# Moving the copy of packed codes out of PSUM on ScalarE, in a four-layer graph kernel with a sparse 8192-node adjacency

**Profiler page.** How to read it: one execution, slowest core, us unless ns; L and a number is a source line. 1 busy time by engine, 2 the same in 40 slices (tenths; PEclk the granted TensorE clock), 3 DMA queues, 4 the chain that set the end, 5 groups by cost and what they waited for, 6 DMA issues and landing times.

```text
span 5382.4 us, 58686 instructions
## 1 busy us (share of the span) xinstructions
PE 2557.9 (48%) x14293; PEld 1748.2 (32%) x14293; DVE 3253.1 (60%) x8631; ACT 2498.9 (46%) x5219; POOL 3299.9 (61%) x3427
## 2 busy tenths in 40 slices
PE   3433343069888864777777398888800000000000
PEld 1111111036666652555555266665600000000000
DVE  5888888378888866898898476666621121212221
ACT  6666665057777754767666177666600000000000
POOL 0000000577777767777777677777767777777776
PEclk7666666579988985888888689989955555555555
DMA  8888885354444435444443454444432222222222
GB/s 343 327 326 339 325 328 227 102 137 137 126 126 130 129 98 138 111 110 113 109 111 97 112 135 130 126 128 129 114 58 58 58 60 59 60 60 60 61 61 55
DMA packets 412484, 741.60 MB, mean 138 GB/s; under 512 B 100518, under 2 KB 339370, under 8 KB 404019
## 3 DMA queue, kind: packets, MB, share of 16 engines
q1 hardware_dynamic: 255220, 452.32, 24.3%
q0 software_dynamic: 110912, 239.54, 18.6%
q10 hardware_dynamic: 46088, 46.68, 2.5%
HBM read 622.41 MB, written 115.80 MB: 137 GB/s over the span
## 4 chain that ended last, share of the span: by engine, by line
POOL 51%; issue 25%; DVE 12%; PE 6%; ACT 3%; DMA 2%; DVEq 0%; ACTq 0%; SPq 0%; POOLq 0%
POOL region L905 27%; POOL region L955 19%; PE banks L1295 3%; POOL table L898 3%; PE banks L1283 1%; POOL out L949 1%; POOL sorted_records L878 1%; DVE found L1363 1%; DVE left_or_z L1368 1%; DVE agg L1582 1%; PE banks L1268 1%; PE banks L1267 1%; DMA new<-x 1%; DVE lst L1442 1%; DVE ids L1447 1%
## 5 line engine op out<-in xcount | busy, mean ns | idle before, releaser
L905 POOL DMA_INDIRECT region<-table,region x1991 | 1932.2, 970 | 615.5 <-issue 604.4
L955 POOL DMA_INDIRECT region<-table,region x1073 | 1022.0, 952 | 328.7 <-issue 326.6
L1295 PE MATMUL banks<-region,eq_or_turned 128*128 128x128 f32 x7168 | 1077.0, 306 | 161.1 <-ACT eq_or_turned L1144 159.8
L1295 PEld LDWEIGHTS banks<-region,eq_or_turned 128*128 128x128 f32 x7168 | 966.4, 214 | 288.2 <-ACT eq_or_turned L1144 264.0
L1736 DVE TENSOR_REDUCE agg<-region 128x128 f32<-128x2176 f32 (+15 forms) x64 | 265.6, 4150 | 1153.6 <-DMA region<-table,region 1153.6
L1655 DVE CUSTOM_DVE_ANT_0 region<-banks,region 128x512 f32<-128x512 f32 x896 | 605.1, 684 | 164.8 <-ACT region L1115 163.0
L1144 ACT ACTIVATE eq_or_turned<-banks 128x512 f32<-128x512 f32 x896 | 503.7, 592 | 413.3 <-PE banks L1283 410.5
L878 POOL DMA_INDIRECT sorted_records<-region,rank_u x64 | 63.8, 997 | 988.7 <-DVE rank_u L1499 969.5
L1193 ACT ACTIVATE region<-row 128x128 f32<-128x128 f32 x64 | 19.8, 309 | 1394.7 <-DMA row<-kept 1394.7
L1115 ACT ACTIVATE region<-banks 128x512 f32<-128x512 f32 x896 | 531.6, 599 | 214.3 <-PE banks L1268 208.4
L1283 PE MATMUL banks<-ident,region 128*128 128x128 f32 x3584 | 564.5, 299 | 26.9 <-DVE region L1679 25.8
(11 more groups left out here) (184 smaller groups left out, 3282.7 us busy)
## 6 DMA issues: line engine op xcount, KB each, us to landing
region<-adj SPq DMA_DIRECT2D x64, 4096.0 KB, 12.6
region<-masks SPq DMA_DIRECT2D x576, 128.0 KB
region<-table,region POOLq DMA_INDIRECT x3064, 2.5
masks<-region SPq DMA_DIRECT2D x320, 128.0 KB
kept<-new ACTq DMA_DIRECT2D x192, 130.0 KB
row<-kept SPq DMA_DIRECT2D x192, 130.0 KB, 2.1
codes<-row ACTq DMA_DIRECT2D x64, 256.0 KB, 7.5
region<-table SPq DMA_DIRECT2D x3, 4224.0 KB, 22.5
```

Source lines behind the costliest of these rows:

```text
L905: nc.gpsimd.indirect_dma_start(gath[x_.g][:, k, :], None, table[x_.l], bass.IndirectOffsetOnAxis(idx_all[:, x_.n, k:k + 1], 0)).then_inc(g ...
L955: nc.gpsimd.indirect_dma_start(gath_last[n % 2][:, k, :], None, table[3], bass.IndirectOffsetOnAxis(idx_all[:, n, k:k + 1], 0)).then_inc(g ...
L1295: last = nc.tensor.matmul(acc_ps, w_eT[:, q % 2, j * P:(j + 1) * P], w_h[:, 4 * c + j, 0:F], start=(c == 0 and j == 0), stop=(c == QUADS - ...
```

**Old kernel.**

| | us |
|---|---|
| median of 3 runs | 5385.07 (5381.29 to 5387.67) |
| the profiled execution | 5384.49 |
| its span | 5382.4 |
| busy over the span: POOL, DVE, PE, ACT | 3299.9, 3253.1, 2557.9, 2498.9 |
| the first stage, to DVE's last work on the lists | about 950 |

**Reference program.**

```python
# layers 0 to 2: attention over the neighbours (layer 1 also drops small shares)
h = jnp.maximum(_layernorm(x), 0.0)
e = leaky_relu((h @ W @ a1)[:, None] + (h @ W @ a2)[None, :])
x = x + elu(softmax(where(adj > 0, e, NEG), axis=1) @ (h @ W))
# layer 3: maximum over the neighbours
h = jnp.maximum(_layernorm(x), 0.0)
x = x + max over neighbours of h
```

**Modification.**

`keep_codes(t - 1, 1 - b)` is called right behind `make_mask(t, b)` and no longer at the end of the iteration. All else is as it was. The last tile's copy stands behind the loop in both.

```diff
                         make_mask(t, b)
+                        if b or first:
+                            keep_codes(t - 1, 1 - b)
                         if not (b and last == PAIRS):
                             node_act_rstd(act, 1 - b, t + 1)
                         features(t, b)
...
                             for c in range(2):
                                 keep_list(2 * (i - 2) + c, c)
-                        if b or first:
-                            keep_codes(t - 1, 1 - b)
             keep_codes(T - 1, 1)
```

**Outcome.** Change in run time: -0.77%.

| | before | after |
|---|---|---|
| median | 5384.41 us (4 runs, 5381.29 to 5387.67) | 5342.49 us (4 runs, 5340.56 to 5350.6) |
| profiled execution, span | 5384.49, 5382.4 | 5350.6, 5348.5 |
| start of DVE's scan (L1493), right behind the first stage | 955.0 | 915.5 |

The ratio is 0.9923, 95% interval 0.9911 to 0.9935: 42 us faster, where 54 were forecast; 5342 lies in the range. The profiled execution is the slowest of its four. Its first stage ended 39.5 us sooner, and from the scan on it took 5348.5 - 915.5 = 4433.0 us against 4427.4 before. The gain is therefore all in the stage of the change, as expected.

The account below looks back on a forecast made before the run. DVE's once-per-pair wait for ACT's copy of the codes was taken to bound the first stage; pairs falling from 28.27 to 26.5 us give 29 x 1.77 + 0.6 + 2.2 = 54.1, so 5385.1 - 54.1 = 5331 us, range 5307 to 5355.

Parts of the forecast that it names:

- Step 1: Odd tile's copy, moved behind the even tile's mask, fills ACT's idling; DVE's wait goes, 2.42 us per pair.
- Step 2: Even tile's copy, moved behind the odd tile's mask: PE ends its codes in time, 1.2 us of cover.
- Step 3: Loop of block, x tile, statistics, mask: 52.90 us for two pairs, 26.45 each; DVE waits about 0.6 for x.
- rival E: Slower: codes transfers beside blocks stretch their landing past 16.2 us; at 17.5, 20 us lost, 5405; chance 0.05.
- Step 4: ACT's copies wait for the previous codes transfer, landing about 1.0 after the block; loop 25.9 us per pair, DVE unhurt.
- theory T: Forecast for blocks in two halves: codes transfers land after 6 to 9 us, ACT's waits for them below 10.
- Step 5: Number of pairs: 31 carry the wait; 29 give 1.77 us each, first 0.6, last 2.2, sum 54.1.
- B: First stage: x tile isn't late, DVE's own 25.85 us per pair counts; gain 75, 5310; chance 0.14.
- C: First stage: code slot or crowded DMA engines set the pace, 27.3 us per pair; gain 31, 5354; chance 0.19.
- D: First stage is bound by its transfers, which need 28.3 us per pair; nothing moves, 5385; chance 0.06.

Follow-up runs that it names:

- early x: Changed kernel with each x tile loaded once, straight into the sorted records, ahead of the adjacency block instead of behind it: 5309.41 us, ratio 0.9862 to before.
- the fastest kernel: Changed kernel with the x tile for the statistics loaded from GpSimd's queue, no longer from SP's queue behind the block: 5291.05 us, ratio 0.9826.

**Why the prediction was right or wrong.**

**Step 1, right.** The wait of 72.7 us is gone. That it hangs on the odd tile's copy alone is shown by the two halves: with only that copy early 50 us are gained, with only the other none. The wait, 2.42 as counted in this step, times 31 is 75, what the change and early x gain together.

**Step 2, right in its bound, not in what it is worth.** PE was in time but once: between 100 and 900 us ACT waited for it at L999 one time, 1.3 us. But I took the move of the even tile's copy as neutral, and it costs 9 us. By the rows the two orders differ in how DVE's wait for x falls, up to 2.8 in some pairs or about 0.74 in each, and in the landing of the x tile. In the loop's terms it is 0.6 us of two pairs from the block's issue to DVE's statistics, 14.11 against 13.51. The even tile's copy brings its codes transfer right behind the odd tile's block, and in the kernels where it does (changed, only the even copy early) the even tiles' blocks land later, 13.4 and 13.2 us in the mean against 12.7 before and 12.9 with only the odd copy early. Why is open.

**Step 3, the mechanism right, one term too small.** The wait for x came, 30.1 us where 10 to 30 were named, though in 18 pairs of the stretch and not in some 30, and taking the x tile out of the loop gives back all of it. ACT's idling before L445 did not fall below 2.5 in every pair: it is 107.3 us in 42 waits, up to 5.1. The sum was 14.40 + 7.46 + 13.1 + 17.94 = 52.90 for two pairs. From the timeline after, with a = 513.94 the end of mv one pair before the rows above: to the even mask 528.09, 14.15; to the block's issue, 7.46; to DVE's statistics, 549.84 - 535.55 = 14.29; and 17.9 to mv of the pair after. That is 53.8, the two-pair distance in the trace. The missed term is "block to landing 12.6, x 0.5 more", 13.1 where it measured 14.3 here and 14.11 in the mean of 23 pairs; the other three terms came within 0.3. This block took 13.8 us to its landing, and the even tiles' blocks 13.4 in the mean, where they had taken 12.7 before. The median of all blocks rose only from 12.6 to 12.7, since the odd tiles' blocks stayed as they were; the longest went from 13.5 to 14.5. The prediction carried the landing of the old order over to the new one; its rival E had the lengthening, and the forecast put it at nothing. That the block ahead was still under way does not explain it, as it was so before too. The 0.41 us a pair over the forecast, times 29, are 12 us, about the whole distance from 5331 to 5342. The range holds the result; its lower end, 26.35 a pair, leaves out the 0.05 for semaphores, and 5328 belongs to 26.40.

**Step 4, the wait right, its reason wrong.** Codes landed after 12.1 us in the median, ACT waited 41 us for them from 0 to 960 us, 1.1 in a case, and DVE was unhurt; without that wait 1.6 us are gained, no more than the spread. But I held that a completion waits for an engine's earlier writes from any queue, by which it would land with its block whatever its queue or size. The x tile from GpSimd's queue landed 2.7 us ahead of its block, and halved packets of the block brought the codes in 2 us sooner. The Trainium skill's other sentence in that section (DMA: Bandwidth & Descriptors, Queues, rings and completion order) is that an engine takes packets from its queues in turn. The traces agree with it in direction: a codes transfer on ACT's queue ends about with the block beside it, an x tile of 2 packets for each engine goes by, and with the block's packets halved the codes come sooner. In size theory T's estimate from even turns, 6 to 9 us, was not met: 10.1 was measured. The prediction weighed the transfers by their size and not by their packets.

**Step 5** held for the count: 31 pairs and the whole wait are 75 us, which the change with early x measured; the 79 with a second output buffer hold 3.2 us of the first searched pair. The 0.6 us for DVE's wait in the first pairs was not checked by itself; DVE's five waits for x in the first 100 us rose together from 39.4 to 43.7.

**The rivals.** B, DVE's own work as the bound, is what every kernel without the late x tile shows, 25.8 to 25.9 a pair and 5305 to 5309 us where I had 5310 (5291 with GpSimd's shorter gathers); in the kernel as changed it did not occur. C is at most 0.16 us a pair. D did not occur, and of E only the direction: the longest of the steady stretch's blocks took 14.5 us where E needs 16.2. The DMA share still rose to 0.92 in the fastest kernel, the table of windows of which has this row:

```profile
400.00:600.00 200.00, 81.83 (x315) 35.85 (x314) 180.56 (x753) 149.58 (x198) 8.03 (x15) 0.71 0.92 363
```

**What to carry to other kernels.**

When a wait is taken off the engine that sets the pace, look at once for the loops that had slack only because of it: here a 64 KB tile, queued behind a 4 MB one, had 2.3 us of cover and the removed wait was 2.4. Such an edit and its companion have to be tried together, since one of them alone shows nothing (here 0 us) and the other shows about half (42 of 75). In a sum for such a loop take the landings of those transfers alone that are in it (here the even tiles' blocks), and expect them to change with what is newly sent beside them: a median over all blocks hid 0.7 us here. Where two like instructions could be moved, try each alone: here the one that was waited for brought 50 us, and its twin took 9 of them back.

**What was not expected of the hardware.**

- The same 64 KB load took 144 packets on SP's queue and 32 on GpSimd's, and landed 6.9 us after its issue instead of with the block ahead of it on SP's queue (12.5 and 12.6 in the median of all x tiles before and after).
- Gathers issued by GpSimd were about 5 ns shorter each, 14 to 16 us over the later stages, in the two kernels that had sent those loads from GpSimd; the cause is open.
- The even tiles' 4 MB blocks took 13.4 us in the mean and up to 14.5 in the changed kernel, 12.7 and up to 13.5 in the kernel before, though in both they were issued about 0.6 us before the block ahead had landed, and the DMA engines were busy for 0.89 of the time in the changed kernel, 0.85 before. The long ones go with a codes transfer sent right behind the block ahead; the cause is open.
